# A fused attention and feed-forward kernel with its first part rebuilt: eight buffers of x, scaling by VectorE, transposes by TensorE, another order of loads

## The diff under test

x gets eight buffers; the last four lie in the space of `vS`, which is not yet written then. SyncE loads eight tiles at once, and each later one when the tile eight before it has been scaled. VectorE scales with (x - mean) * (1/sqrt) in one operation. TensorE transposes each scaled tile in eight matmuls with the identity into PSUM bank 6 or 7, shared in turn with rope, and ScalarE reads the bank into `xnT`. Square roots and reciprocals are taken for two tiles at once. The small bias products move from bank 6 to bank 5. The units of "q" go group by group instead of by chunk, and `FIRST` spells out where each tile is read ("S", "RT", "N"), turned ("T") and used. GpSimd starts its weight loads after tile 1 has landed, two more after tile 4, the first four attention weights after tile 7, and the last two slots of the ring after tile 9.

```diff
--- before.py
+++ after.py
@@ -137,16 +137,38 @@
 
 
 
-UNITS = [(0, 0), (0, 1), (1, 0), (1, 1), (0, 2), (1, 2), (2, 0), (2, 1), (2, 2),
-         (0, 3), (1, 3), (2, 3), (3, 0), (3, 1), (3, 2), (3, 3)]
+UNITS = [(g, ch) for g in range(4) for ch in range(4)]
 EARLY_HT = 3
-FIRST = [("ff", 0), ("w", 0), ("w", 1), ("w", 2), ("w", 3), ("q", 0), ("w", 4),
-         ("ff", 1), ("w", 5), ("q", 1), ("w", 6), ("w", 7), ("q", 2), ("w", 8), ("q", 3), ("w", 9),
-         ("ff", 2), ("w", 10), ("q", 4), ("w", 11), ("q", 5), ("q", 6), ("w", 12), ("q", 7),
-         ("w", 13), ("q", 8), ("w", 14),
-         ("ff", 3), ("w", 15), ("q", 9), ("w", 16), ("q", 10), ("w", 17), ("q", 11), ("w", 18),
-         ("q", 12), ("w", 19), ("q", 13), ("w", 20), ("q", 14), ("w", 21), ("w", 22), ("w", 23),
-         ("q", 15)]
+
+
+def _first():
+
+
+    def read(tiles):
+        return [("S", t) for t in tiles] + [("RT", tiles[0], len(tiles))] + [("N", t) for t in tiles]
+
+    def turn(tiles):
+        return [("T", t) for t in tiles]
+
+    def ff(ht, ch):
+        return [("ff", ht, ch)]
+
+    out = read([0, 1]) + turn([0]) + read([2, 3]) + turn([1, 2, 3])
+    out += read([4, 5]) + ff(0, 0) + turn([4, 5]) + read([6, 7]) + turn([6, 7])
+    out += ff(0, 1) + ff(1, 0) + ff(1, 1)
+    out += [("w", 0), ("w", 1), ("w", 2), ("w", 3)]
+    out += read([8, 9]) + [("q", 0)] + turn([8, 9]) + read([10, 11]) + [("q", 1)] + turn([10, 11])
+    out += ff(0, 2) + ff(1, 2) + ff(2, 0) + ff(2, 1) + read([12, 13]) + ff(2, 2) + turn([12, 13])
+    out += read([14, 15]) + [("q", 2), ("w", 4)] + turn([14, 15])
+    out += ff(0, 3) + ff(1, 3) + [("w", 5)] + ff(2, 3) + [("w", 6), ("q", 3), ("w", 7)]
+    for n in range(4, 16):
+        out += [("q", n), ("w", 4 + n)]
+        if n >= 12:
+            out += [("w", 8 + n)]
+    return out
+
+
+FIRST = _first()
...
+    for e in FIRST:
+        if e[0] == "ff":
+            for kind in "GU":
+                emit([(kind, e[1], e[2])], 8)
+        elif e[0] == "w":
+            emit([("W", e[1])], 8)
+        elif e[0] == "q":
+            plan.append(("Q", e[1]))
+            if e[1] >= 1:
+                plan.append(("R", e[1] - 1))
         else:
-            normalise(4 * UNITS[a][1] + 4)
-            plan.append(("Q", a))
-            clock += 16
-            normalise(4 + (clock + 12) // 14)
-            if a >= 1:
-                plan.append(("R", a - 1))
-                clock += 4
+            plan.append(e)
...
 
 
+READS_67 = []
+for _e in PLAN:
+    if _e[0] == "T":
+        READS_67.append((_e[1], 6 + _e[1] % 2))
+    elif _e[0] == "R":
+        READS_67 += [(("q", _e[1]), 6), (("k", _e[1]), 7)]
+READ_NO = {u[0]: n for n, u in enumerate(READS_67)}
+
+
+def free_67(what):
+
+    n = READ_NO[what]
+    before = [m for m in range(n) if READS_67[m][1] == READS_67[n][1]]
+    return before[-1] + 1 if before else 0
+
+
...
         xst = [early(1024, F32) for _ in range(4)]
+        xst += [vS[:, i * 2048:(i + 1) * 2048].bitcast(F32) for i in range(4)]
         xn = [early(1024, BF16) for _ in range(4)]
         raw = [early(1024, BF16) for _ in range(NRAW)]
         wp = [early(4096, BF16) for _ in range(3)]
...
+        xnT3 = xnT[:].rearrange("p (c t) -> p c t", c=NCT)
+
+        def chunk_read(ch):
+
+            return READ_NO[4 * ch + 3] + 1
 
...
             def load_x(tt):
-                sy.dma_start(out=xst[tt % 4], in_=dram["x"][tt * 128:(tt + 1) * 128, :]
-                             ).then_inc(x_in[tt % 4], 16)
-
-            for tt in range(4):
+                sy.dma_start(out=xst[tt % 8], in_=dram["x"][tt * 128:(tt + 1) * 128, :]
+                             ).then_inc(x_in[tt % 8], 16)
+
+            def load_tables(ch):
+                sl = slice(ch * 512, (ch + 1) * 512)
+                sy.dma_start(out=cos_f[:, sl], in_=dram["cos"][:, sl]).then_inc(tab_in[ch], 16)
+                sy.dma_start(out=sins_f[:, sl], in_=dram["sins"][:, sl]).then_inc(tab_in[ch], 16)
+
+            for tt in range(8):
                 load_x(tt)
-            for tt in range(NT):
-                sy.wait_ge(nrm_s, tt + 1)
-                sy.dma_start_transpose(
-                    out=xnT[:].rearrange("p (c t) -> p c t", c=NCT)[:, :, tt * 128:(tt + 1) * 128],
-                    in_=xn[tt % 4]).then_inc(xnT_in[tt % 4], 16)
-                if tt + 4 < NT:
-                    load_x(tt + 4)
-                if tt % 4 == 2:
-
-                    sl = slice(tt // 4 * 512, (tt // 4 + 1) * 512)
-                    sy.dma_start(out=cos_f[:, sl], in_=dram["cos"][:, sl]
-                                 ).then_inc(tab_in[tt // 4], 16)
-                    sy.dma_start(out=sins_f[:, sl], in_=dram["sins"][:, sl]
-                                 ).then_inc(tab_in[tt // 4], 16)
-
+            for tt in range(8, NT):
+                sy.wait_ge(nrm_v, tt - 7)
+                load_x(tt)
+                if tt == 11 or tt == 15:
+                    load_tables(tt // 4 - 2)
+            load_tables(2)
+            load_tables(3)
 
             def load_xt(ch):
...
 
+            po.wait_ge(x_in[1], 16)
             for n in range(NSLOT):
                 weight(n)
                 if n == 1:
 
-                    po.wait_ge(x_in[1], 16)
-            for n in range(NRAW):
-                po.wait_ge(nrm_s, n + 1)
-                raw_tile(n)
+                    po.wait_ge(x_in[4], 16)
+                if n == 3:
+
+                    po.wait_ge(x_in[7], 16)
+                    for m in range(NRAW):
+                        raw_tile(m)
+                    po.wait_ge(x_in[1], 32)
             nxt = NSLOT
             for e in PLAN:
...
                     pe.wait_ge(done[FB[k]], FU[k] + 1)
-                for b in range(4):
-                    pe.wait_ge(xnT_in[b], xn_count(4 * ch + 4, b))
+                pe.wait_ge(ev_67, chunk_read(ch))
+                if u == 1:
+
+                    pe.wait_ge(bias_v, 2)
                 if u >= 2:
                     pe.wait_ge(qk_v, 4 * (u - 1))
                 for kd in range(2):
...
                 mm(bank(7), cst("ident"), kc, True, False)
                 mm(bank(7), cst("perm"), ks, False, True).then_inc(rope_mm, 1)
+
+            def turn(tt):
+                pe.wait_ge(nrm_v, tt + 1)
+                if free_67(tt):
+                    pe.wait_ge(ev_67, free_67(tt))
+                out = bank(6 + tt % 2).bitcast(BF16)
+                for ct in range(NCT):
+                    ins = pe.transpose(out[:, ct * 128:(ct + 1) * 128],
+                                       xn[tt % 4][:, ct * 128:(ct + 1) * 128], cst("ident"))
+                ins.then_inc(turn_mm, 1)
 
             def item(k, a, b):
...
-                            pe.wait_ge(xnT_in[b4], xn_count(4 * ch + 4, b4))
+                        pe.wait_ge(ev_67, chunk_read(ch))
                     for ct in range(a, b):
                         ins = mm(ps, slot[w % NSLOT][:, ct * 128:(ct + 1) * 128],
...
 
-            def stats(pr):
-                for tt in (2 * pr, 2 * pr + 1):
-                    s = st[:, tt * 16:(tt + 1) * 16]
-                    x = xst[tt % 4]
-                    ve.wait_ge(x_in[tt % 4], 16 * (tt // 4 + 1))
-                    ve.bn_stats(s[:, 0:6], x[:, 0:512]).then_inc(stat_v, 1)
-                    ve.bn_stats(s[:, 6:12], x[:, 512:1024]).then_inc(stat_v, 1)
-                    ve.wait_ge(stat_v, 3 * tt + 2)
-                    ve.bn_aggr(s[:, 12:14], s[:, 0:12]).then_inc(stat_v, 1)
-                for tt in (2 * pr, 2 * pr + 1):
-                    s = st[:, tt * 16:(tt + 1) * 16]
-                    ve.wait_ge(root_s, tt + 1)
-                    ve.reciprocal(s[:, 14:15], s[:, 14:15]).then_inc(scale_v, 1)
-                    ve.wait_ge(scale_v, 2 * tt + 1)
-                    ve.tensor_scalar(s[:, 15:16], s[:, 12:13], s[:, 14:15], -1.0,
-                                     ALU.mult, ALU.mult).then_inc(scale_v, 1)
+            st3 = st.rearrange("p (t k) -> p t k", t=NT)
+
+            def stats(tt):
+                s = st[:, tt * 16:(tt + 1) * 16]
+                x = xst[tt % 8]
+                ve.wait_ge(x_in[tt % 8], 16 * (tt // 8 + 1))
+                ve.bn_stats(s[:, 0:6], x[:, 0:512]).then_inc(stat_v, 1)
+                ve.bn_stats(s[:, 6:12], x[:, 512:1024]).then_inc(stat_v, 1)
+                ve.wait_ge(stat_v, 3 * tt + 2)
+                ve.bn_aggr(s[:, 12:14], s[:, 0:12]).then_inc(stat_v, 1)
+
+            def scales(tt, n):
+
+                ve.wait_ge(root_s, tt // 2 + 1)
+                s = st3[:, tt:tt + n, 14:15]
+                ve.reciprocal(s, s).then_inc(scale_v, 1)
+
+            def scale(tt):
+                s = st[:, tt * 16:(tt + 1) * 16]
+                ve.wait_ge(scale_v, tt // 2 + 1)
+                if tt >= 4:
+                    ve.wait_ge(turn_mm, tt - 3)
+                ve.tensor_scalar(xn[tt % 4], xst[tt % 8], s[:, 12:13], s[:, 14:15],
+                                 ALU.subtract, ALU.mult).then_inc(nrm_v, 1)
+
```

(94 more changed lines are left out.)

## What the kernel has to compute

```python
xn = _layernorm(x, axis=-1)                      # (x - m) / sqrt(v + 1e-5)
# attention: 16 heads of 64, latent 32
qkv = xn @ c_attn_w.T + c_attn_b
q, k, v = heads of qkv
q_lat = q @ q2l_w.T + q2l_b;  k_lat = k @ kv2l_w.T + kv2l_b;  v_lat = v @ kv2l_w.T + kv2l_b
q_lat, k_lat = rope(q_lat), rope(k_lat)
q_for_k = q_lat @ wqk_w.T + wqk_b
att = softmax(causal(q_for_k @ k_lat.T * 32 ** -0.5))
y = heads_back(att @ v_lat @ l2o_w.T + l2o_b)
s = y @ cproj_w.T + cproj_b
# feed-forward: integer weights of 3072 x 1024, scaled by 1/127
h = silu(xn @ wg.T) * (xn @ wu.T)
g = silu(h @ wd.T)
return x + s * g
```

## Where the time went without the edit

| | before |
|---|---|
| time, median of 3 runs | 1013.5 us |
| the profiled execution | 1010.14 us |
| span of its slowest core | 1008.6 us |
| TensorE (PE) busy | 886.2 us (88%) |
| VectorE (DVE) busy | 620.2 us (61%) |
| ScalarE (ACT) busy | 480.7 us (48%) |
| packets and data moved by DMA | 56342, 60.77 MB |
| chain that ended last: PE | 77% |
| chain that ended last: issue, DVE, ACT | 6%, 6%, 6% |
| chain that ended last: DMA, SyncE queue | 2%, 2% |

### One profiled run, no edit

The page is one execution under the profiler, slowest core; times in us unless marked ns, Lnnn a source line. Parts: engine busy times, 40 slices in busy tenths (PEclk is TensorE's granted clock), DMA queues, the critical chain, the costliest instruction groups (busy, mean ns, idle before and its releaser), DMA issues.

```text
span 1008.6 us, 21823 instructions; the slowest of 8 cores (1000.5 to 1008.6 us)
## 1 busy us (share of the span) xinstructions
PE 886.2 (88%) x8102; PEld 385.5 (38%) x8236; DVE 620.2 (61%) x888; ACT 480.7 (48%) x641; POOL 100.3 (10%) x173
## 2 busy tenths in 40 slices
PE   1265799999999999999999998999999999997885
PEld 1022344444444444343343343444444444443332
DVE  3124533568899899998999993332633453247656
ACT  2065533322222322223222226787778777777771
POOL 2000002000000000000000001101201222011000
PEclk9977899999999999999999999999999999999997
DMA  9867626300121212122121211101101243016544
GB/s 173 185 157 156 126 43 95 52 1 1 21 43 22 38 26 34 31 32 32 25 41 22 42 21 23 33 3 32 25 10 33 30 68 54 2 43 192 150 136 155
DMA packets 56342, 60.77 MB, mean 60 GB/s; under 512 B 20144, under 2 KB 40624, under 8 KB 56240
## 3 DMA queue, kind: packets, MB, share of 16 engines
q0 software_dynamic: 18192, 27.62, 18.8%
q1 hardware_dynamic: 38048, 31.75, 11.4%
HBM read 74.39 MB, written 8.39 MB: 82 GB/s over the span
## 4 chain that ended last, share of the span: by engine, by line
PE 77%; issue 6%; DVE 6%; ACT 6%; DMA 2%; SPq 2%; DVEq 0%; ACTq 0%; another core or an unknown queue 0%
PE PS L629 77%; SPq L522 2%; ACT pT L1127 2%; DVE Lc L967 1%; DVE Dc L979 1%; DMA hbuf<-x 1%; DMA xnT<-hbuf 1%; ACT hbuf L1088 1%; ACT L1081 1%; DVE hbuf L1010 0%; DVE mp L943 0%; ACT xnT L1127 0%; ACT L1160 0%; ACT pT L1160 0%; ACT pT L1163 0%
## 5 line engine op out<-in xcount | busy, mean ns | idle before, releaser
L629 PE MATMUL PS<-xnT,ring 128*128 128x512 bf16 x1491 | 359.4, 386 | 56.3 <-DMA xnT<-hbuf 37.4
L943 DVE TENSOR_REDUCE mp<-PS 128x2 f32<-128x1024 f32 (+3 forms) x320 | 325.9, 1061 | 43.3 <-PE PS L629 40.4
L629 PEld LDWEIGHTS PS<-xnT,ring 128*128 128x128 bf16 x1536 | 141.9, 99 | 228.6 <-issue 88.0
L1127 ACT ACTIVATE pT<-PS 128x1024 bf16<-128x1024 f32 (+1 forms) x192 | 180.2, 992 | 37.0 <-PE PS L629 36.3
L629 PE MATMUL PS<-hbuf,ring 128*128 128x512 bf16 x706 | 173.3, 380 | 13.4 <-issue 11.0
L1163 ACT ACTIVATE pT<-PS 128x512 bf16<-128x512 f32 x96 | 57.3, 596 | 139.2 <-PE PS L629 135.3
L1160 ACT ACTIVATE pT<-PS 128x512 bf16<-128x512 f32 x96 | 57.3, 597 | 139.0 <-PE PS L629 137.5
L629 PE MATMUL PS<-qT,kT 32*128 32x256 bf16 (+2 forms) x1267 | 85.9, 279 | 21.8 <-ACT pT L1127 7.1
L629 PEld LDWEIGHTS PS<-hbuf,ring 128*128 128x128 bf16 x768 | 65.4, 97 | 88.8 <-issue 27.7
L979 DVE COPY Dc<-PS 128x512 f32<-128x512 f32 x32 | 22.1, 692 | 115.6 <-PE PS L629 115.5
L1127 ACT ACTIVATE xnT<-PS 128x1024 bf16<-128x1024 f32 (+1 forms) x72 | 63.2, 930 | 8.7 <-PE PS L629 8.7
(11 more groups left out here) (77 smaller groups left out, 690.8 us busy)
## 6 DMA issues: line engine op xcount, KB each, us to landing
hbuf<-x SPq DMA_DIRECT2D x16, 512.0 KB, 6.5
hbuf<-xT SPq DMA_DIRECT2D x32, 256.0 KB, 6.5
out<-hbuf SPq DMA_DIRECT2D x32, 256.0 KB, 2.5
ring<-wg POOLq DMA_DIRECT2D x24, 256.0 KB, 3.8
ring<-wu POOLq DMA_DIRECT2D x24, 256.0 KB, 4.5
hbuf<-wqkv POOLq DMA_DIRECT2D x24, 256.0 KB, 4.7
ring<-wd POOLq DMA_DIRECT2D x24, 256.0 KB, 5.6
vS<-wcp POOLq DMA_DIRECT2D x8, 256.0 KB, 5.1
```

Source lines behind the costliest of these rows:

```text
L629: return pe.matmul(out, lhsT, rhs, start=start, stop=stop, skip_group_check=True)
L943: ve.tensor_reduce(mp_buf(t, g)[:, 2 * hp:2 * hp + 2, c], pr[:, :, 0:N], AX.X, ALU.max).then_inc(m_v, 1)
L1127: sc.activation(probs(n)[:, hp * 1024:(hp + 1) * 1024].rearrange("p (h q) -> p h q", h=2)[:, :, 0:N], PS[:, b * 512:(b + 2) * 512].rearran ...
```

## Expected

The prediction took TensorE to be bound by its input where the change acts, idle from 20 to 45 us. Terms of -16 - 22 + 13 = -25 us, subtracted from 1013.5 us, gave 988 us, range 974 to 1003.

## Timing with the edit

Change in run time: +0.56%.

The changed kernel takes 1016.25 us (median of 7 runs), the kernel before 1010.21 us (median of 7); the ratio is 1.0056, 95% interval 1.0044 to 1.0069. So a rebuild that let TensorE's projections start some 20 us earlier moved the time by 6 us, the wrong way. (The 1013.5 us given ahead of the prediction is the median of the first three of the seven runs before.) One run of the changed kernel took 1149.61 us, with four cores at a granted clock of about 0.81, and the ratio leaves such slow runs out.

What follows compares the result with a forecast made beforehand.

Steps and rivals of the forecast that it cites:

- TensorE starts 16 us earlier, and that is worth 16 us: Start of the kernel: first chunk ready near 29 us, so TensorE starts 16 us earlier; counted as -16 us.
- The second chunk is ready near 41 us: Early projections: second chunk of x ready near 41 us, with three pairs of projections for each new chunk.
- Of 39 us of idle time and low clock between 45 and 140 us, 22 go: From 45 to 140 us: 28 us idle and about 11 lost to low clock; 22 expected to go, counted as -22 us.
- The 128 transposes cost 13 us, all on the path: New TensorE transposes of x: 128 at 102 ns each, all on the path, counted as +13 us.
- the estimated 1.2: Scaling of x moved to VectorE: about 1.2 us more per tile, estimated from a 0.68 us statistic over 512 columns.
- What is won before 140 us shifts the rest, which the change doesn't touch: From 140 us on: TensorE busy 58.41 of 60 us at clock 1.00, so nearly all of -25 us reaches the end.
- the predicted sum of -25 us: Whole kernel: -16 for the earlier start, -22 between 45 and 140 us, +13 for transposes, making -25 us.
- The strongest way to no gain is that loads bind, as DMA is saturated, and leaves 1003 us: DMA saturated from 20 to 45 us: x and weights late, only 10 us won, 1003 us; within 2% had chance 0.34.

## Review

### Why the prediction of 988 us was wrong

The main cause of the measured 1016.25 us is the order of the last eight folds of attention weights. Each of four pairs shares one buffer, so TensorE waits four times for a load that can only start when the first of the pair is through, 17.6 us in all, and works part of the time behind each at a low clock (0.82 of full over these 40 us, and 0.56 from 181.2 to 187.7 us, near the lower of its two levels). With these folds put in another order and nothing else changed the kernel took 989.4 us, 26.9 us less. With the same pairs put into the kernel before, that kernel took 1040.16 us, 29 us more.

Point by point:

- *TensorE starts 16 us earlier, and that is worth 16 us.* The start held, and more: the first projection begins at 25.69 us instead of 45.23. Its worth did not. By 45 us TensorE has done 32 matmuls of projection, which take 7.2 us at full clock (twice the 3.6 us of sixteen); the rest of the time it transposes, waits, or runs slowly. So this term was about 7 us and not 16. Here is the timeline of the changed kernel there:

```profile
22.50 1.86 PE L709 MATMUL PS<-cb_s,hbuf 128*128 128x128 bf16 x16 [3.54 <-DVE hbuf L933]
...
23.61 1.94 ACT L1140 ACTIVATE xnT<-PS 128x1024 bf16<-128x1024 bf16 x2 [1.64 <-PE PS L709]
...
25.69 5.67 PE L657 MATMUL PS<-xnT,ring 128*128 128x512 bf16 x16 [1.32 <-ACT xnT L1140]
...
31.20 1.06 PE L709 MATMUL PS<-cb_s,hbuf 128*128 128x128 bf16 x16
...
37.01 1.87 PE L709 MATMUL PS<-cb_s,hbuf 128*128 128x128 bf16 x16 [4.75 <-DVE hbuf L933]
...
40.20 5.25 PE L657 MATMUL PS<-xnT,ring 128*128 128x512 bf16 x16 [1.33 <-ACT xnT L1140]
```

- *The second chunk is ready near 41 us.* It is used at 40.20 us.
- *Of 39 us of idle time and low clock between 45 and 140 us, 22 go.* Now 12.65 us are idle and 82.35 us of work at 0.95 lose about 4, so some 17 of 39 are left and 22 are gone. It held on this core; on the others the clock in this stretch was 0.91 to 0.96.
- *The 128 transposes cost 13 us, all on the path.* They are busy for 11.4 us, but not all on the path. Half of them, busy 6.7 us, run before 45 us, where TensorE mostly had no projection ready and stood 17.6 us for the scaling; the other half are busy 4.7 us. By the timeline above 16 of them take 1.06 us at full clock, and 1.87 us at 37.01 us, where the granted clock was 0.50. So this term was about 5 us and not 13. The scaling takes VectorE 0.81 us a tile, not the estimated 1.2, and the read from PSUM takes ScalarE 1.02 us, as estimated.
- *What is won before 140 us shifts the rest, which the change doesn't touch.* This is the step that failed. The first part runs on to about 210 us in the kernel before, and the change does touch it there: it lists the last projections and folds anew. The prediction took that stretch over from the trace of the kernel before, 58.41 us of work in 60, and so put the order of the folds at nothing. The lacking term measured +26.9 us, and the predicted sum of -25 us was used up by it.
- *The strongest way to no gain is that loads bind, as DMA is saturated, and leaves 1003 us.* Loads did bind, but at another place and not for bandwidth: that the time came out within 2% all the same is not owed to the mechanism named here. DMA was at 1.04 from 20 to 45 us and TensorE started early all the same; where it stood still, DMA was at 0.19. What counted was the way of one load, 3.6 to 3.8 us from issue to landing, on the path four times.

Without the pairs 989.4 us were measured against the 988 predicted, 21.4 us below the kernel before in the same series (1010.84 us) where 25 were forecast. In part that is luck, as two terms missed in opposite ways. From the traces I estimate 7 us for the early start, 22 for the stretch from 45 to 140 us, and against them 5 us for transposes and 3 idle from 140 to 165 us, in all some 21 (the row maxima start 19.2 us earlier, at 189.1 instead of 208.3 us). The forecast had 16 and 22 against 13, and subtracted its 25 from 1013.5 us, about 3 more than the median of all runs before.

The Trainium skill, page DMA: Bandwidth & Descriptors, section Rules for kernel authors, advises to issue a DMA early, compute, and wait for it late. The traces agree: the same loads cost 17.6 us of waiting where nothing lay between a buffer's release and its next use, and none in the order where two projections and three other folds did.

On the clock: the trace of the changed kernel shows 1.00 from 140 us to the first of the four waits and 0.82 over the stretch of the waits, 165 to 205 us; sixteen matmuls of 512 columns behind the first three waits took 4.78, 6.19 and 5.30 us where they had taken 3.62. With 18 throwaway matmuls ahead of each of the four waits the clock stayed at 1.00 and the kernel took 1007.6 us. The Trainium skill, page TensorE: Matmul & The Clock Gate, section Part 1, says that the clock is no boost but a gate: it is throttled to 1.2 GHz by default and activity releases it to 2.4 GHz. The trace agrees where TensorE stood still and where it was kept busy in the waits. It is why a wait costs more than its length: the row maxima start 25.3 us later than in the order without these waits, for 17.6 us of waiting. With the waits filled they start 18.5 us later, so 6.7 us of the 25.3 are the clock's.

What stays open: 25.3 of the 26.9 us lie ahead of the row maxima. The other 1.6 us come later, and so do 1.9 of the 8.7 us that filling the waits won. On four cores of the changed kernel the granted clock reads 0.99 from 620 to 800 us where the kernel before has 1.00. But in the kernel with the folds in another order, the fastest, it reads 0.98 or 0.99 on all cores from 800 to 980 us, so this does not settle it.

### What to carry to other kernels

When a list of work is reordered, walk it once against each ring of buffers. Two uses of one buffer back to back put the whole way of a load on the path, here with DMA at 0.19, and two projections and three other folds between them took it off. How little between them would do was not tried. A wait of TensorE costs its length and the low clock behind it, here about a third on top, so a gain won at the start of a part can be lost at its end. And when a large change moves the time little, compare the two traces stretch by stretch up to where they run alike again: here a gain of some 21 us and a loss of 27 lay within 200 us of each other.

### What the runs showed of the hardware

Throwaway matmuls in a wait made the kernel 8.7 us faster although they did nothing useful: 72 of them kept the granted clock at 1.00 through waits that otherwise brought it to 0.82. Transposes by TensorE are far cheaper in a row than alone: 16 of 128x128 took 1.06 us together at full clock, 66 ns each, while the record of one of them lasts 219 ns. The granted clock of the profile can read too high near the start: at 22.50 us it reads 1.00, and yet 16 transposes took 1.86 us there, much as at 37.01 us, where they took 1.87 and it reads 0.50. And eight tiles of x loaded at once, with the weights' loads held back behind tile 1, did not hold the first tile up: its first statistic began at 10.41 us, where it began at 10.67 us in the kernel before with four tiles.
